# A decoder layer on eight cores: context keys and the last turned queries written by VectorE, biases as 33-row fp32r matmuls, a context load in two parts and a new order

## The chip, the cores and the metric

One Trainium2 chip, eight cores, each with its own engines: TensorE (PE, matmuls into PSUM), VectorE (DVE), ScalarE (ACT), GpSimd (POOL) and SyncE (SP, which here issues the DMAs). Every core computes one of the eight batch elements and nothing passes between them. The metric is the device time of the slowest core in microseconds; the median of three runs of the kernel before is 69.72 us (69.57 to 69.76).

## The reference

Per core, x is 256 tokens of 256 features in fp32. Three blocks follow one another, each closed by a layer norm:

```
# 1. self-attention: 16 heads of 16, 4 key/value groups, rotary, causal
q = x @ Wq + bq;  k = x @ Wk + bk;  v = x @ Wv + bv
x = LN(x + softmax(causal(rope(q) @ rope(k).T / 4)) @ v @ Wo + bo)
# 2. cross-attention to 64 context tokens: 16 heads of 16
q = x @ Wq.T + bq;  k = ctx @ Wk.T + bk;  v = ctx @ Wv.T + bv
p = softmax(clip(where(mask, q @ k.T / 4, -1e4), -50, 50))
d = clip(residual_scale, 0, 0.3) * (p @ v @ Wo.T + bo)
x = LN(x + LN(d) * gamma + beta)
# 3. ffn: shared expert plus a weight from the two largest gate logits
y = relu(x @ up) ** 2 @ down + (x @ expert) * sum(top2(x @ gate))
x = LN(x + LN(y) * gamma + beta)
```

## The kernel before, in words

Tokens are two tiles of 128 (`t` = 0, 1), features two chunks of 128 (`c`), the four key groups two pairs (`gp`). Every engine has a program of its own, written out by hand as a list of calls (TensorE from L740, ScalarE from L965, VectorE from L1267, POOL from L299); the engines meet only by semaphores, and each works its list strictly in order. So a call that waits holds all calls below it.

Self-attention. `project_qkv` makes queries, keys and values in four PSUM banks; `bias_rows` (L442) adds the bias there, as a matmul of a 128-row matrix whose first row is ones with a 128-row matrix whose first row is the bias, both fp32. ScalarE copies the banks (`keep_qkv`), VectorE and POOL rotate (`turn_cos`, `turn_sin`, `turned`, `turn_add`). Keys and queries are split in a rounded part and a rest (`split_hi` on ScalarE, `split_lo` on VectorE) and stacked along the contraction, so that a single fp32r matmul keeps nearly fp32 precision. `turn_k` and `turn_q` turn the stacks by identity matmuls, and `keep_k` and `keep_q` on ScalarE copy them back to `kz` and `qT`.

Twelve score tiles are made twice. First with queries as rows (`scores_for_max`), for VectorE's `row_max`, which writes each query's maximum into the stack; then the queries are turned again with it (`turn_q_max` into `bank_kt`, copied by ScalarE's `keep_q_max`), and `scores` gives keys as rows with the maximum already taken off; ScalarE's `exps` follows, and on diagonal tiles POOL's `causal`. Tiles 0 to 3 are those of token tile 0, tiles 4 to 11 those of tile 1; tiles 8 to 11 need the last turned queries, `keep_q_max(1, 1)`. `sums` and `values` multiply by ones and by v, VectorE's `inverse_sums` (reciprocals) and `weighted` divide, `residual_out` adds x plus bias through identity matmuls, `project_out` is the output projection, then statistics, spread and norm give `x1`.

Cross-attention. `project_ctx` (L464) makes context keys and values in one call, in two parts of `bank_warm`. ScalarE's `keep_ctx_keys` (L899) writes the keys in `k_bd`, four pieces of 128x64 with bias and a parity mask as scale; VectorE's `keep_ctx_values` the values. `turn_x1` and `keep_features` give x1 with features as rows, `project_xq` the queries, `cross_scores`, `cross_exps` (ScalarE), `clip` (VectorE), `cross_sums`, `cross_values`, `bias_xout` (L666, two identity matmuls for the rounded bias and its rest), `project_xout`.

FFN. `ffn_up`, `relu` and `square_high` on ScalarE, `square_units` on VectorE, `ffn_down_hi` and `ffn_down_lo` with weights split in `wdn_hi` (ScalarE's `down_high`) and `wdn_lo` (POOL's `down_low`); `expert` makes expert output and gate logits. `keep_warm(n)` issues n fillers on TensorE.

One helper `copy` on ScalarE (L857) stands for many calls, so rows are told apart by their tiles.

## Time and profile before

| | |
|---|---|
| median of the runs | 69.72 us |
| the profiled execution | 70.18 us, span 68.5 us on core 0 (cores: 67.5 to 68.5) |
| PE busy | 59.6 us, 87% of the span |
| DVE busy | 47.8 us, 70% |
| ACT busy | 34.4 us, 50% |
| POOL busy | 30.4 us, 44% |
| chain that ended last, by engine | PE 57%, ACT 17%, DVE 15%, issue 4% |
| HBM read | 5.68 MB, all loads landed by slice 14 of 40 |
| granted TensorE clock | full in slices 1 to 38, half in the last two |

The busy time is an average over stages: an engine at 50% can be the only one that counts in one of them. The chain names what the end of the program waited for, step by step back to its start; the timeline gives start and duration of each group of instructions and, in brackets, the idle time before it and what ended it. A duration holds the drain of an instruction, so the next of the same engine can start 0.05 to 0.15 us before it ends; what an instruction costs its queue is the distance between two starts.

### The profile page before, as it was taken

How to read it: one execution, taken by the hardware profiler on the slowest of the kernel's cores; microseconds unless marked ns; L12 is line 12 of the kernel's file. 1: busy time of each engine (PE TensorE's matmuls, PEld its weight loads, DVE VectorE, ACT ScalarE, POOL GpSimd, SP SyncE). 2: the span in 40 equal slices, each digit the busy share in tenths (PEclk: the TensorE clock that was granted, in tenths of full speed). 3: DMA queues.
4: the chain of work that ended last, by engine and by line, in shares of the span. 5: the costliest groups of instructions: out<-in, count | busy, mean ns of one | idle time of the engine just before them, and what ended most of it. 6: DMA issues, size and time to landing. Idle time of an engine off the chain costs nothing.

```text
span 68.5 us, 1581 instructions; the slowest of 8 cores (67.5 to 68.5 us)
## 1 busy us (share of the span) xinstructions
PE 59.6 (87%) x565; PEld 48.8 (71%) x565; DVE 47.8 (70%) x140; ACT 34.4 (50%) x82; POOL 30.4 (44%) x58
## 2 busy tenths in 40 slices
PE   1999999999998999998998988989999999995000
PEld 1999999798764547545567856969998999993000
DVE  3770667799999047377798677783888729988840
ACT  0600286949589999995170034219359456220010
POOL 5910343000049995969204540397339991033200
PEclk9999999999999999999999999999999999999955
DMA  0779999999995100000000000000000000000012
GB/s 0 205 220 192 267 263 291 316 314 324 334 344 220 43 5 0 0 10 0 0 0 0 14 0 0 0 0 10 0 0 0 0 0 0 0 0 0 0 66 87
DMA packets 1593, 6.04 MB, mean 88 GB/s; under 512 B 177, under 2 KB 690, under 8 KB 1330
## 3 DMA queue, kind: packets, MB, share of 16 engines
q1 hardware_dynamic: 1584, 5.94, 28.7%
q8 instruction: 4, 0.07, 0.4%
q14 instruction: 3, 0.02, 0.1%
q10 hardware_dynamic: 2, 0.00, 0.0%
HBM read 5.68 MB, written 0.26 MB: 87 GB/s over the span
## 4 chain that ended last, share of the span: by engine, by line
PE 57%; ACT 17%; DVE 15%; issue 4%; POOLq 1%; POOL 1%; DVEq 0%
PE bank_warm L428 7%; ACT probs L916 6%; PE tile_a L703 6%; PE tile_b L703 5%; PE tile_b L594 3%; ACT wdn_hi L857 3%; PE tile_a L528 3%; DVE bn L1109 2%; PE bank_s L551 2%; PE tile_a L455 2%; PE tile_b L528 2%; PE bank_s L455 2%; ACT k_bd L904 2%; PE bank_s L647 2%; DVE sx L1158 2%
## 5 line engine op out<-in xcount | busy, mean ns | idle before, releaser
L338 POOL TENSOR_SCALAR_AFFINE_SELECT probs<-probs 128x512 f32<-128x512 f32 x8 | 5.0, 634 | 9.5 <-ACT probs L916 9.4
L428 PE MATMUL bank_warm<-warm 128*128 128x128 bf16 x55 | 5.3, 273 | 1.4 <-DVE warm L1267 1.4
L349 POOL TENSOR_TENSOR wdn_lo<-wdn,wdn_hi 128x256 fp32r<-128x256 f32 x8 | 6.3, 812 | 0.5 <-ACT wdn_hi L857 0.5
L916 ACT ACTIVATE probs<-bank_s 128x512 f32<-128x512 f32 x10 | 5.7, 603 | 1.2 <-PE bank_s L551 1.1
L330 POOL TENSOR_TENSOR rstd_r<-mv_r,neghalf 128x1 f32<-128x1 f32 x4 | 2.2, 550 | 8.4 <-DVE mv_r L1120 8.3
L428 PEld LDWEIGHTS bank_warm<-warm 128*128 128x128 bf16 x55 | 4.6, 126 | 1.6 <-DVE warm L1267 1.4
L1162 DVE RECIPROCAL rec<-tile_b 128x128 f32<-128x128 f32 x4 | 3.7, 940 | 2.8 <-PE tile_b L560 2.8
L373 POOL TENSOR_TENSOR x_beta<-x,late 128x256 f32<-128x256 f32 x4 | 2.9, 731 | 3.4 <-DVE x L1128 3.4
L1103 DVE TENSOR_REDUCE q_stk<-tile_a 128x2 fp32r<-128x512 f32 (+1 forms) x6 | 4.1, 689 | 0.4
L319 POOL TENSOR_TENSOR rot_s<-qk,first 128x96 f32<-128x96 f32 (+1 forms) x4 | 1.9, 466 | 5.6 <-ACT qk L857 5.6
L551 PE MATMUL bank_s<-qT,kz 128*128 128x512 f32 x10 | 4.2, 456 | 0.2 <-ACT probs L916 0.2
L1103 DVE TENSOR_REDUCE q_stk<-tile_b 128x2 fp32r<-128x512 f32 (+1 forms) x6 | 4.1, 688 | 0.0
L703 PE MATMUL tile_a<-x2T,wup 128*128 128x128 f32 x32 | 4.0, 278 | 0.0
L703 PEld LDWEIGHTS tile_a<-x2T,wup 128*128 128x128 f32 x32 | 3.8, 192 | 0.2 <-ACT x2T L857 0.2
L703 PE MATMUL tile_b<-x2T,wup 128*128 128x128 f32 x32 | 3.9, 275 | 0.0
L1109 DVE BATCH_NORM_STATS2 bn<-tile_b 128x6 f32<-128x256 f32 x4 | 1.7, 430 | 2.9 <-PE tile_b L594 2.9
L703 PEld LDWEIGHTS tile_b<-x2T,wup 128*128 128x128 f32 x32 | 3.7, 192 | 0.0
L1047 DVE TENSOR_TENSOR rot_c<-qk,first 128x192 f32<-128x192 f32 (+1 forms) x4 | 1.3, 352 | 2.7 <-ACT qk L857 2.7
L560 PE MATMUL tile_b<-probs,ones_pad 128*32 128x256 f32 x48 | 3.2, 385 | 0.0
L560 PE MATMUL tile_a<-probs,v_pad 128*32 128x256 f32 x48 | 3.2, 381 | 0.0
L349 POOL TENSOR_TENSOR h_lo<-probs,h_hi 128x256 fp32r<-128x256 f32 x4 | 2.8, 736 | 0.0
L528 PE MATMUL tile_a<-kz,qT 128*128 128x256 f32 (+1 forms) x8 | 2.8, 386 | 0.0
(200 smaller groups left out, 183.3 us busy)
## 6 DMA issues: line engine op xcount, KB each, us to landing
wup<-up_dram SPq DMA_DIRECT2D x1, 1024.0 KB, 15.9
wdn<-down_dram SPq DMA_DIRECT2D x1, 1024.0 KB, 18.1
late<-late_dram SPq DMA_DIRECT2D x1, 776.0 KB, 14.6
proj<-proj_dram SPq DMA_DIRECT2D x1, 768.0 KB, 11.4
ctx_pack<-ctx_dram SPq DMA_DIRECT2D x1, 643.5 KB, 7.9
early<-early_dram SPq DMA_DIRECT2D x1, 640.5 KB, 9.8
first<-first_dram SPq DMA_DIRECT2D x1, 352.0 KB, 3.4
out_dram<-out_sb SPq DMA_DIRECT2D x2, 128.0 KB, 2.2
```

What stands on the lines that cost most here:

```text
L338: pool.affine_select(out=tile, in_=tile, compare_op=ALU.is_ge, fill=0.0, base=0, pattern=[[0, R], [1, P]], channel_multiplier=-1)._wait_ge ...
L349: return pool.tensor_tensor(lo, whole, hi.bitcast(F32), ALU.subtract)
L373: pool.tensor_tensor(dst[:, t, :], src[:, t, :], row(beta), ALU.add)._wait_ge(done, t + 1).then_inc(dst_done, 1)
L428: filler = nc.tensor.matmul(bank_warm[:, 0:P], warm[:, :], warm[:, :], start=True, stop=True)
L528: part = nc.tensor.matmul(blocks[:, 2 * i:2 * i + 2, :], qT[:, gp, t, r * P:(r + 1) * P], kz[:, 2 * gp:2 * gp + 2, 0:keys], start=(i == 0) ...
L551: nc.tensor.matmul(out_bank[:, :], kz[:, g, kt * P:(kt + 1) * P], qT[:, g // 2, t, :], start=True, stop=True)._wait_ge(qmT_kept, 2 * t + g ...
L560: last = nc.tensor.matmul(out_bank[PAIR * g:PAIR * (g + 1), 0:C * P].rearrange("p (c q) -> p c q", q=P), weights(kt, g)[:, DH * (1 - odd): ...
L703: last = nc.tensor.matmul(up_units(t, j, j + 1), wup[:, c, j * P:(j + 1) * P], x2T[:, t, c, :], start=(c == 0), stop=(c == C - 1))
L916: nc.scalar.activation(probs[:, g, t + kt, :], exp_banks[n][:, :], ACT.Exp, scale=SCALE)._wait_ge(st_done, n + 1).then_inc(exp_done, 1)
L1103: nc.vector.tensor_reduce(q_stk[:, t, first:first + heads, AT_MAX], max_banks[n][:, :].rearrange("p (r k) -> p r k", k=keys), AX.X, ALU.ma ...
L1109: sums = nc.vector.bn_stats(bn[:, NORMS.index(name), t, 0:6], rows_of(name, t))
L1162: nc.vector.reciprocal(rec[:, t, c, :], tile_b[t][:, c * P:(c + 1) * P])._wait_ge(sum_done, t + 1).then_inc(rec_done, 1)
```

## The change

- The four key writes of the context go from ScalarE to VectorE, behind the first norm; the copy of the last turned queries (`keep_q_max(1, 1)`) also goes to VectorE, among the reciprocals.
- The context load is two DMAs: keys' part with columns and mask, then `early`, then the values' part. `project_ctx(False)` makes the keys where all was made before, one query turn earlier; `project_ctx(True)` the values behind the first output projection.
- The bias is loaded to rows 0 and 32 of a 33-row tile. VectorE rounds both and writes the rest over row 32; `bias_rows` is one fp32r matmul of 33 rows, with ones in rows 0 and 32. It waits for VectorE's two instructions instead of the DMA. `bias_xout` is made in the same way, one matmul instead of two.
- All five lists have a new order. On TensorE the first sums and values come ahead of score tiles 4 to 7, both `expert` calls ahead of `ffn_down_lo(0, 0)`, and six of the fillers go ahead of the second cross bias. On POOL more of `down_low` comes before the cross-attention.

The core of the diff (the order of POOL's, ScalarE's and VectorE's lists is shown in part, by rows further down):

```diff
-        ctx_pack = sb("ctx_pack", [P, C * 2 * S2 + 2 * C * D + 6 + 1])
+        ctx_k = sb("ctx_k", [P, C * S2 + C * D + 6 + 1])
+        ctx_v = sb("ctx_v", [P, C * 2 * S2 + C * D])
...
-        bias_w = sb("bias_w", [P, QKV])
-        ones_k = sb("ones_k", [P, P])
+        bias_b = sb("bias_b", [LOW + 1, QKV])
+        bias_r = sb("bias_r", [LOW + 1, QKV], F32R)
+        ones_r = sb("ones_r", [LOW + 1, P], F32R)
...
-            sp.dma_start(ctx_pack[:, :], ctx_d).then_inc(ctx_in, 16)
+            sp.dma_start(ctx_k[:, :], ctx_k_d).then_inc(ctx_k_in, 16)
             sp.dma_start(early[:, :], early_d).then_inc(early_in, 16)
+            sp.dma_start(ctx_v[:, :], ctx_v_d).then_inc(ctx_v_in, 16)
...
-                bias = nc.tensor.matmul(qkv_banks[t][part][:, 0:PART], ones_k[:, :],
-                                        bias_w[:, part * PART:(part + 1) * PART], start=not closes, stop=closes)
+                bias = nc.tensor.matmul(qkv_banks[t][part][:, 0:PART], ones_r[:, :],
+                                        bias_r[:, part * PART:(part + 1) * PART], start=not closes, stop=closes)
                 if closes:
-                    bias._wait_ge(bias_in, 16)
+                    bias._wait_ge(bias_lo_done, 1)
...
-                add_rows(t, bo_hi[:, :], bo_lo[:, :], xexp_done, 4 * t + 2)
+                nc.tensor.matmul(tile_b[t][:, 0:D], ones_r[:, :], bo_r[:, :], start=True,
+                                 stop=False)._wait_ge(xexp_done, 4 * t + 2)
...
+            def bias_parts():
+                nc.vector.tensor_copy(bias_r[:, :], bias_b[:, :])._wait_ge(bias_in, 16).then_inc(bias_hi_done, 1)
+                nc.vector.tensor_tensor(bias_r[LOW:LOW + 1, :], bias_b[LOW:LOW + 1, :],
+                                        bias_r[LOW:LOW + 1, :].bitcast(F32),
+                                        ALU.subtract)._wait_ge(bias_hi_done, 1).then_inc(bias_lo_done, 1)
...
+            def keep_q_max_v(t, gp):
+                nc.vector.tensor_copy(qT[:, gp, t, :], bank_kt[:, :])._wait_ge(qmT_done, 2 * t + gp + 1).then_inc(qmT_kept, 1)
+
+            def keep_ctx_keys():
+                dve.wait_ge(small_set, 1)
+                for c in range(C):
+                    for odd in range(2):
+                        last = nc.vector.tensor_scalar(k_bd[:, c, odd * S2:(odd + 1) * S2],
+                                                       bank_ctx_k[:, c * S2:(c + 1) * S2], cols[:, 4 + odd:5 + odd],
+                                                       bk_half[:, odd, c:c + 1], ALU.mult, ALU.add)
...
-            turn_cos(0, 0)
+            bias_parts()
+            turn_sin(0, 0)
```

TensorE's list from the first projection to the first scores. `bias_w` and `bias_r` are the bias, `tile_a`, `tile_b` and `bank_s` PSUM banks, `bank_warm` holds the context. Before:

```order
L455 MATMUL tile_a<-first 128x192 x2
L446 MATMUL tile_a<-bias_w,ones_k 128x192
L446 MATMUL tile_b<-bias_w,ones_k 128x192
L446 MATMUL bank_s_0<-bias_w,ones_k 128x192
L455 MATMUL tile_b<-second,first 128x192 x2
L446 MATMUL bank_s_1<-bias_w,ones_k 128x192
L455 MATMUL bank_s_0<-first,third 128x192 x2
L455 MATMUL bank_s_1<-second,third 128x192 x2
L486 MATMUL bank_kt<-ident_r,k_stk 128x128 x2
L496 MATMUL tile_a<-ident_r,q_stk 128x128 x4
L496 MATMUL tile_b<-ident_r,q_stk 128x128 x4
L468 MATMUL bank_warm<-ctx_pack 128x64 x4
```

And in the changed kernel:

```order
L458 MATMUL tile_a<-first 128x192 x2
L449 MATMUL tile_a<-bias_r,ones_r 128x192
L449 MATMUL tile_b<-bias_r,ones_r 128x192
L449 MATMUL bank_s_0<-bias_r,ones_r 128x192
L449 MATMUL bank_s_1<-bias_r,ones_r 128x192
L458 MATMUL tile_b<-second,first 128x192 x2
L458 MATMUL bank_s_0<-first,third 128x192 x2
L458 MATMUL bank_s_1<-second,third 128x192 x2
L493 MATMUL bank_kt<-ident_r,k_stk 128x128 x2
L503 MATMUL tile_a<-ident_r,q_stk 128x128 x4
L471 MATMUL bank_warm<-ctx_k 128x64 x4
L535 MATMUL tile_a<-kz,qT 128x256 x2
```

All four bias matmuls now stand ahead of the second projection, and the first scores come before the second query turn.

ScalarE's list from the fifth score tile (the second row of `probs<-bank_s_0` here) to x1 with features as rows (`x1T`). Before:

```order
L857 ACTIVATE qT<-bank_kt 128x512
L904 ACTIVATE k_bd<-bank_warm,bk_half,ctx_pack 128x64 x4
L857 ACTIVATE xbo_hi<-x_bo 128x256
L916 ACTIVATE probs<-bank_s_0 128x512
L916 ACTIVATE probs<-bank_s_1 128x512
L916 ACTIVATE probs<-tile_a 128x512
L916 ACTIVATE probs<-tile_b 128x512
L857 ACTIVATE xbo_hi<-x_bo 128x256
L857 ACTIVATE bo_hi<-bo_rs 128x256
L916 ACTIVATE probs<-bank_s_0 128x512
L916 ACTIVATE probs<-bank_s_1 128x512
L857 ACTIVATE weg_hi<-late 128x528
```

In the changed kernel, from the copy of the third turned queries on:

```order
L865 ACTIVATE qT<-bank_kt 128x512
L865 ACTIVATE weg_hi<-late 128x528
L865 ACTIVATE xbo_hi<-x_bo 128x256 x2
L912 ACTIVATE probs<-bank_s_0 128x512
L912 ACTIVATE probs<-bank_s_1 128x512
L912 ACTIVATE probs<-bank_s_0 128x512
L912 ACTIVATE probs<-bank_s_1 128x512
L912 ACTIVATE probs<-tile_a 128x512
L912 ACTIVATE probs<-tile_b 128x512
L912 ACTIVATE probs<-bank_s_0 128x512
L865 ACTIVATE wdn_hi<-wdn 128x512 x2
L912 ACTIVATE probs<-bank_s_1 128x512
```

The key writes and a copy of turned queries are gone; `x1T` follows with two `wdn_hi` copies behind it, where all four stood ahead of it.

VectorE's list from the last row maximum to the first reciprocal of token tile 1. Before:

```order
L1103 TENSOR_REDUCE q_stk<-tile_b 128x2
L1162 RECIPROCAL rec<-tile_b 128x128 x2
L1177 TENSOR_TENSOR attnT<-tile_a,rec 128x128 x2
L1109 BN_STATS bn<-tile_b 128x6
L1120 BN_AGGR mv_r<-bn 128x2
L1128 TENSOR_SCALAR x<-tile_b,mv_r,rstd_r 128x256
L1260 TENSOR_SCALAR xwo_rs<-proj,rs 128x512
L1094 TENSOR_TENSOR v_bd<-bank_warm,early 64x4x2x8 x4
L1162 RECIPROCAL rec<-tile_b 128x128
```

In the changed kernel:

```order
L1117 TENSOR_REDUCE q_stk<-tile_b 128x2
L1275 TENSOR_SCALAR xwo_rs<-proj,rs 128x512
L1176 RECIPROCAL rec<-tile_b 128x128 x2
L1191 TENSOR_TENSOR attnT<-tile_a,rec 128x128
L1084 CAST qT<-bank_kt 128x512
L1191 TENSOR_TENSOR attnT<-tile_a,rec 128x128
L1279 TENSOR_SCALAR bo_rs<-early,rs 128x256
L1123 BN_STATS bn<-tile_b 128x6
L1134 BN_AGGR mv_r<-bn 128x2
L1142 TENSOR_SCALAR x<-tile_b,mv_r,rstd_r 128x256
L1090 TENSOR_SCALAR k_bd<-bank_warm,ctx_k,bk_half 128x64 x4
L1108 TENSOR_TENSOR v_bd<-bank_warm,early 64x4x2x8 x4
```

The copy `qT<-bank_kt` and the four `k_bd` are new there, and `xwo_rs` moved ahead of the reciprocals.

## Rows read from the trace of the kernel before

**Rows 1.** Busy us (x instructions) by stretch: PE, PEld, DVE, ACT, POOL; clock, DMA, GB/s

```profile
21.40:31.50 10.10, 9.89 (x102) 5.29 (x101) 5.51 (x14) 10.04 (x23) 8.52 (x13) 1.00 0.07 27
31.50:46.20 14.70, 13.31 (x204) 10.11 (x203) 11.75 (x31) 3.98 (x13) 6.14 (x11) 1.00 0.01 2
```

**Rows 2.** The chain that ended last, in order of time: start, us, what

```profile
6.25 0.64 PE tile_a L446 x2
...
8.49 0.33 PE bank_s L446 x2
...
12.35 0.92 PE bank_warm L473 x4
...
21.11 0.24 PE bank_s L551
...
23.69 1.28 ACT k_bd L904 x4
...
29.37 2.08 ACT wdn_hi L857 x4
...
32.48 0.45 PE tile_a L612 x4
32.93 1.00 PE tile_a L560 x16
...
38.09 0.12 PE tile_b L591
...
43.33 0.80 PE bank_warm L428 x14
```

**Rows 3.** Timeline of VectorE: start, us, instruction, out<-in, count, idle before

```profile
4.77 0.21 DVE L1289 CAST ident_r<-ident 128x128 fp32r<-128x128 f32 x1
...
7.29 0.36 DVE L1047 TENSOR_TENSOR rot_c<-qk,first 128x192 f32<-128x192 f32 x1 [2.31 <-ACT qk L857]
...
13.99 0.69 DVE L1103 TENSOR_REDUCE q_stk<-tile_a 128x4 fp32r<-128x512 f32 x1
14.60 0.68 DVE L1103 TENSOR_REDUCE q_stk<-tile_b 128x4 fp32r<-128x512 f32 x1
...
21.76 0.68 DVE L1103 TENSOR_REDUCE q_stk<-tile_b 128x2 fp32r<-128x512 f32 x1
```

**Rows 4.** Timeline of ScalarE, 8.5 to 13.6 us

```profile
8.53 0.33 ACT L857 ACTIVATE qk<-tile_b 128x192 f32<-128x192 f32 x1 [1.27 <-PE tile_b L455]
...
10.93 0.60 ACT L857 ACTIVATE qT<-tile_a 128x512 fp32r<-128x512 f32 x1 [0.29 <-PE tile_a L496]
11.81 0.31 ACT L857 ACTIVATE k_stk<-qk_rot 128x128 fp32r<-128x128 f32 x1 [0.29 <-DVE qk_rot L1066]
...
12.80 0.72 ACT L857 ACTIVATE q_stk<-qk_rot 128x256 fp32r<-128x256 f32 x2
```

**Rows 5.** Timeline of VectorE, behind the last maximum

```profile
24.91 1.77 DVE L1162 RECIPROCAL rec<-tile_b 128x128 f32<-128x128 f32 x2 [2.47 <-PE tile_b L560]
26.60 0.42 DVE L1177 TENSOR_TENSOR attnT<-tile_a,rec 128x128 f32<-128x128 f32 x2
...
29.93 0.48 DVE L1260 TENSOR_SCALAR xwo_rs<-proj,rs 128x512 f32<-128x512 f32 x1
...
32.97 0.35 DVE L1150 TENSOR_SCALAR qxT<-tile_a,ctx_pack 128x128 f32<-128x128 f32 x1 [0.44 <-PE tile_a L612]
...
34.48 0.42 DVE L1209 TENSOR_TENSOR bo_lo<-bo_rs,bo_hi 128x256 fp32r<-128x256 f32 x1
35.02 1.18 DVE L1158 TENSOR_SCALAR sx<-sx,hi_clip 128x256 f32<-128x256 f32 x4
...
50.98 0.85 DVE L1205 TENSOR_TENSOR x2T_lo<-x2T,x2T_hi 128x256 fp32r<-128x256 f32 x1
```

**Rows 6.** Timeline of TensorE (one row) and of POOL (one row)

```profile
27.08 1.03 PE L594 MATMUL tile_b<-proj,attnT 128*128 128x256 f32 x4
...
29.96 3.10 POOL L349 TENSOR_TENSOR wdn_lo<-wdn,wdn_hi 128x256 fp32r<-128x256 f32 x4 [0.53 <-ACT wdn_hi L857]
```

More of the change, by code:

```diff
@@ L462, in project_qkv, with project_ctx @@
                     tokens.then_inc(qkv_done, 1)
-            def project_ctx():
-                for oc in range(C):
-                    for c in range(C):
-                        part = nc.tensor.matmul(bank_ctx_k[:, oc * S2:(oc + 1) * S2], xwk[:, c, oc * P:(oc + 1) * P],
-                                         ctxT[:, c, 0:S2], start=(c == 0), stop=(c == C - 1))
-                        if oc == 0 and c == 0:
-                            part._wait_ge(ctx_in, 16)
-                for c in range(C):
-                    last = nc.tensor.matmul(bank_ctx_v, ctxT[:, c, :], xwv[:, c, :],
-                                            start=(c == 0), stop=(c == C - 1))
-                last.then_inc(ctx_done, 1)
+            def project_ctx(values):
+                if not values:
+                    for oc in range(C):
+                        for c in range(C):
+                            part = nc.tensor.matmul(bank_ctx_k[:, oc * S2:(oc + 1) * S2],
+                                                    xwk[:, c, oc * P:(oc + 1) * P], ctxT_k[:, c, :],
+                                                    start=(c == 0), stop=(c == C - 1))
+                            if oc == 0 and c == 0:
+                                part._wait_ge(ctx_k_in, 16)
+                else:
+                    for c in range(C):
+                        last = nc.tensor.matmul(bank_ctx_v, ctxT_v[:, c, :], xwv[:, c, :],
+                                                start=(c == 0), stop=(c == C - 1))
+                        if c == 0:
+                            last._wait_ge(ctx_v_in, 16)
+                    last.then_inc(ctx_done, 1)
             def turn_k(t):
@@ L758, in _ @@
             turn_q(1, 1)
+            turn_q_max(0, 0)
             scores_for_max(3)
-            turn_q_max(0, 0)
             scores_for_max(4)
             scores_for_max(5)
-            scores_for_max(6)
             scores(0)
             turn_q_max(0, 1)
+            scores_for_max(6)
+            scores(1)
             scores_for_max(7)
+            scores(2)
             scores_for_max(8)
-            scores(1)
-            scores(2)
+            scores(3)
             scores_for_max(9)
+            scores_for_max(10)
+            scores_for_max(11)
             turn_q_max(1, 0)
-            scores_for_max(10)
-            scores(3)
-            scores_for_max(11)
+            sums(0, 0)
+            values(0, 0)
             scores(4)
@@ L778, in _ @@
             scores(6)
+            residual_out(0)
             scores(7)
-            sums(0, 0)
-            values(0, 0)
             scores(8)
@@ L897, in keep_q @@
                 copy(qT[:, gp, t, :], bank_q[gp][:, :])._wait_ge(qT_done, 2 * t + gp + 1).then_inc(qT_kept, 1)
-            def keep_ctx_keys():
-                act.wait_ge(small_set, 1)
-                for c in range(C):
-                    for odd in range(2):
-                        last = nc.scalar.activation(k_bd[:, c, odd * S2:(odd + 1) * S2],
-                                                    bank_ctx_k[:, c * S2:(c + 1) * S2], ACT.Identity,
-                                                    bias=bk_half[:, odd, c:c + 1], scale=cols[:, 4 + odd:5 + odd])
-                        if c == 0 and odd == 0:
-                            last._wait_ge(ctx_done, 1)
-                last.then_inc(kbd_done, 1)
             def keep_q_max(t, gp):
@@ L970, in _ @@
             keep_qkv(1, 0)
+            keep_qkv(1, 1)
+            keep_k(0)
+            keep_q(0, 0)
             split_hi(0, 1)
-            keep_qkv(1, 1)
-            keep_q(0, 0)
             split_k_hi(1)
-            keep_k(0)
             split_hi(1, 0)
```

155 lines of the change are left out of this document (80 added, 75 removed).

## The prediction

> **What bounds the kernel now.** I read the table of busy time by stretch first, then the chain that ended last in order of time, then each engine's timeline around the changed instructions. From 21.4 to 31.5 us ScalarE is busy 10.04 of 10.10 us [rows 1]: that stretch is ScalarE's queue and nothing else. In the chain the reader is to see two of its blocks that nothing near them needs at once: the four context-key writes (1.28 us) and the four `wdn_hi` copies (2.08 us), which end at 31.45 and only then let the copy of x1T begin [rows 2]. From 31.5 to 46.2 us no engine is full; there the chain passes between TensorE, VectorE and ScalarE [rows 1]. Ahead of 21.4 us there are two stages. Until 13.99 us the first queries and keys are projected, rotated, split and turned; then VectorE takes 12 row maxima, from 13.99 to 21.76 + 0.68 = 22.44 us, one every 0.61 us when it is fed [rows 3].
>
> The profiled execution took 70.18 us with a span of 68.5, so 1.7 us lie around the span; the median of the timed runs is 69.72, 0.46 lower. The sum is made on the trace and its difference then taken from 69.72.
>
> **Part 1: the biases.** Each of the four fp32 bias matmuls over 192 columns is two passes. In the chain the first takes 0.64 us and the last 0.33 [rows 2]; the second is like the first and the third like the last. So the matmuls ahead of about 7.3 us run at half the later rate, as 1.2 GHz against 2.4, although the column of the granted clock stands at full. Together 0.64 + 0.64 + 0.33 + 0.33 = 1.94 us. The new one, fp32r in one pass, is not in the trace; the nearest row is a 256-column fp32r matmul of 0.12 us at the later rate [rows 2]. Lower bound 0.09 (its 192 columns at full rate), upper bound 0.32 (half of 0.64, as if nothing but the second pass went). I take 0.18, twice the lower one, since all four fall in the slow stretch: 0.7 us for four. So the first group closes 0.64 - 0.18 = 0.46 us sooner, and the second group starts 1.94 - 0.33 - 0.7 = 0.9 us sooner, of which I give 0.3 back because its own two matmuls then still run partly at the slow rate: 0.6 us at ScalarE's copy of 8.53 [rows 4].
>
> The price is a new wait. TensorE now waits for two VectorE instructions that follow the bias DMA. VectorE ends its `ident_r` cast at 4.77 + 0.21 = 4.98 [rows 3], plus 0.17 for one memset more: 5.15. The cast of 384 columns lies between 0.21 (the one of 128) and 0.63 (three of it), I take 0.45; the subtraction of 384 columns, from 0.36 for 192 [rows 3] and 0.42 for 256 [rows 5], is 0.54 by the slope and 0.84 at most. That ends near 6.2, and TensorE comes to its first bias at 6.25 [rows 2]: hidden, with 0.1 to spare. At the upper ends it is 6.65 and 0.4 us late, and all behind it, since the first group, the rotation and the turns queue there.
>
> **Part 2: ScalarE's order until the first maximum.** Between 8.53 and 13.52 (12.80 + 0.72) ScalarE handles eleven things and stands idle 0.29 us before the copy at 10.93 and 0.29 before the split at 11.81 [rows 4]. The new order puts the second `qk` copy, `keep_k(0)` and `keep_q(0,0)` where it waited for rotations. I count the 0.6 us of part 1 and these 0.58: the splits end 1.2 us sooner, and the first maximum moves from 13.99 to 12.8. The key half of the context moved past one query turn; its load is now half as long, so it needs no wait. The maxima are fed much as before, so I leave the stage at 22.44 - 13.99 = 8.45 us; last maximum done at 21.25. Its lower bound is 12 x 0.61 + 0.6 for the small ones between = 7.9.
>
> **Part 3: from the last maximum to the cross scores.** VectorE now runs `xwo_rs` (0.48, of which 0.41 until the next starts), two reciprocals (1.77, 1.70 until the next), one product of the two (0.42 for two: 0.15) and then the copy of the last turned queries [rows 5]. The copy reads 512 columns of PSUM; the nearest row is a maximum over 512 columns of PSUM, 0.68 [rows 3]; bounds 0.5 and 0.95. 21.25 + 0.41 + 1.70 + 0.15 + 0.69 = 24.2. Four score matmuls wait for it (0.24 each [rows 2]): 25.2. Behind them TensorE has work in one piece: two output projections (1.03 with its drain, 0.9 without [rows 6]) 26.1; the context values, moved here, 0.92 [rows 2] 27.0; sums 0.9, values 1.0, x1 turned 0.2, sums 0.9, the cross queries 2 x 0.45, values 1.0 [rows 2], together 4.9: 31.9. In the trace the same point is 32.93 + 1.00 = 33.93. That is -2.0 us. ScalarE is off the path there: it lost 1.28 and one queries' copy, does `weg_hi` and `xbo_hi` while it waits for the fifth score tile, and has two of four `wdn_hi` copies behind x1T. What is late next is TensorE. The normalization of x1 hides behind the context values, sums and values (2.8 us of TensorE); POOL's diagonals must be done before the sums.
>
> The key writes on VectorE, four of 128x64 from PSUM, have as nearest row 0.35 for 128x128 with a bias [rows 5]: 0.27 each, 0.8 in all, at most 1.3 as on ScalarE. They stand behind the first x1 and ahead of the context values, and the reciprocal after them waits for TensorE's sums until about 30.0. Hidden; if they took 1.3 or more, the reciprocal and then the cross queries' copy come up to 0.5 us late.
>
> **Part 4: middle and tail.** The chain from the clips to the last up-projection keeps its order. 14 fillers take 0.80 us ahead of the second cross sums [rows 2]; with six of them moved ahead of the bias they fall into the wait for it: -0.15. One bias matmul instead of two, twice 0.12, lies in waits: 0. VectorE's square ahead of `second_norm(1)` adds 0.1; `routed_lo` earlier takes 0.1 off. But POOL now works on four to six `wdn_lo` (3.10 for four [rows 6]) up to about 33.5, just when the clips start, at 35.02 - 1.9 = 33.1. The trace shows what that costs: an fp32r rest of 256 columns takes VectorE 0.42 us alone and 0.85 with POOL at work [rows 5]. One such collision, 0.4, with a chance of a half: +0.2, bounds 0 and 0.75. The Trainium skill has this as a lock: in "SBUF — State Buffer" (section "SBUF: two separate sides") a VectorE instruction with two SBUF inputs, or in a two-port mode, and a GpSimd instruction take one shared port pair in turns, whole instructions at a time. By that rule each collision is paid in full; what that makes of the time is rival F.
>
> **Sum:** -2.0 - 0.15 + 0 + 0.2 = about -1.9, 70.18 to 68.3 on the profiled scale and 69.72 to 67.8 on that of the runs.
>
> **Rivals.**
> A, the forecast, -1.5 to -2.4 (67.3 to 68.2).
> B, part 1 turns against itself: the bias lands late or the two VectorE instructions take their upper ends, and VectorE's new queue (maxima, `xwo_rs`, reciprocals, copy) adds another 0.3. For it: the spare is 0.1 us. Against: the trace shows no wait for the bias DMA. 0.4 + 0.3 + 0.3 of clips dearer: -0.9, 68.8.
> F, the collisions in full: two `wdn_lo` of 3.10 / 4 = 0.78 us lie over the clips and hold them up nearly two times, less what overlaps anyway: +0.75 instead of +0.2, -1.35, 68.4. For it: 0.42 against 0.85 [rows 5]. Against: POOL's end at 33.5 is near the clips' start at 33.1, and a little earlier it misses them.
> C, more than forecast: the maxima run at 0.61 throughout (-0.6) and scores come sooner: -2.7, 67.0. For it: ScalarE and TensorE both lose work in that stage; against: each tile waits for the maximum of the one two or four before it to free its bank.
> D, no change: VectorE's copy alone lets score tiles 8 to 11 go, behind two reciprocals; if also x1 comes late behind POOL's diagonals, TensorE's one piece has a hole of 1 to 2 us: 69.7.
> E, slower: TensorE's clock. Its order now has short holes between 9 and 14 us and around 23 us, where it waits for ScalarE's splits and VectorE's copy. The price is in the trace: the first stretch, where matmuls run at half rate, has 0.64 for what later takes 0.33 [rows 2]. If the rate falls for about 3.5 us of TensorE work, it adds 3.3: -1.9 + 3.3, 71.1. It decides from 1.9 us of work on. Against it: the present order has holes too and the granted clock is 1.00 in both stretches of [rows 1] and full in every slice of the profile's page until the last two. The Trainium skill, "TensorE: Matmul & The Clock Gate" (part 1, on the clock gate), says that the throttled state is the default and activity releases it; the trace agrees for the start, by the durations of [rows 2], not by the clock column.
>
> **Chances.** A 0.46, B 0.16, F 0.10, C 0.08, D 0.08, E 0.12. Within 0.3% is +-0.2 us, about what a measurement of this kernel can tell from no change: three quarters of D, 0.06. Faster: A, B, F, C and a little of D, 0.81; slower: E and a little of D, 0.13. The likeliest is 67.8. The range leaves out E, D and half of C: 66.9 to 69.3.
>
> **What would show it.** Right: first maximum near 12.8 and last near 21.2; ScalarE idle before the fifth exponential; the last turned queries' copy on VectorE ending near 24.2; the first cross scores near 32; from there all shifted alike. Part 1 wrong: TensorE idle before its first bias. Part 3 wrong: holes in TensorE between 25 and 32, or key writes over 1.3 us that end the wait of a reciprocal. Part 4 wrong: clips longer than 1.18 for four [rows 5]. The whole is wrong if the clock column falls below 1 before 60 us.

## The result: slower, because one core in four lags

The changed kernel takes 71.06 us (median of 6 runs, 70.21 to 75.9) against 69.74 us of the kernel before beside it (6 runs, 69.57 to 69.82); the ratio is 1.0106, 95% interval 1.006 to 1.0153. The forecast was 67.8 us and a range from 66.9 to 69.3, so it was wrong, and in its sign too.

The spans of the cores tell at once that there are two groups. This is the view of the cores for the profiled execution of the changed kernel (span, mean granted TensorE clock):

```profile
core 0: 67.2 us, clock 0.982
core 1: 67.0 us, clock 0.972
core 2: 66.7 us, clock 0.987
core 3: 69.8 us, clock 0.987
core 4: 66.4 us, clock 0.976
core 5: 68.6 us, clock 0.976
core 6: 66.4 us, clock 0.993
core 7: 68.4 us, clock 0.976
```

Five cores have 66.4 to 67.2 us, about 1.2 less than the 67.5 to 68.5 of the eight cores before. Three have 68.4 to 69.8. In this execution the mean clock doesn't tell them apart. The metric is the slowest core, and over the six runs 12 of 48 core spans are more than 1 us above the median of 67.1, at least one in every run, and not always on the same cores. I call them late cores. Before, 1 of 508 core spans was late (64 executions beside the experiments, median 67.7). In some executions of many kernels one or more cores show a mean clock of 0.82 to 0.90 and take 71 to 74.5 us; those cores are in none of the counts, those executions in none of the medians below unless it is said, and the ratios leave out every execution far above its kernel's fastest, so that they say too little where late cores are many.

Where a late core loses its time the chain of waits shows. Here it is of the changed kernel until the first score tile, first for core 0 (span 67.2), then for core 5 (68.6); columns as in [rows 2]:

```profile
4.87 1.39 PE tile_a L458 x4
6.26 0.52 PE tile_a L449
6.78 0.14 PE tile_b L449
6.92 0.22 PE bank_s L449 x2
7.14 0.85 PE tile_b L458 x4
7.99 1.31 PE bank_s L458 x8
...
11.32 0.47 PE tile_a L535 x2
```

```profile
4.88 1.39 PE tile_a L458 x4
6.27 0.47 PE tile_a L449
6.74 0.21 PE tile_b L449
6.95 0.43 PE bank_s L449 x2
7.38 1.58 PE tile_b L458 x4
8.96 2.22 PE bank_s L458 x8
...
13.16 0.47 PE tile_a L535 x2
```

Both run the same instructions, both in step until 6.27. Then the four matmuls of the second group take 0.85 us on the one and 1.58 on the other, the eight behind them 1.31 and 2.22. Core 5's TensorE goes on at half rate, as at 1.2 GHz, where core 0's has gone over to 2.4 GHz. The rise comes on core 5 near 10.6 us: until then one of its matmuls over 192 columns and 128 rows starts every 0.32 us, behind it every 0.16 or 0.17. From its first score tile on, core 5 runs 1.84 us behind core 0, and is as far behind at its last output tile. Core 7 is the same; core 3 also got its first load 0.7 us late and rises near 13.2.

By the starts of the matmuls, the rise came between about 5 and 7.4 us on all eight cores of the kernel before, by 7.2 on five cores of the changed one, and at 10.5 to 13.2 on the three late ones. The Trainium skill, "TensorE: Matmul & The Clock Gate" (part 1, on the clock gate), says that activity releases the throttle and that the number of slow matmuls at the start differs between runs of one kernel. The trace agrees: 5 to 7.4 us is such a spread, and in the kernel before it did little harm.

On the ordinary cores the rest went in the foretold direction. VectorE on core 0 of the changed kernel, which answers to [rows 3] and [rows 5]:

```profile
12.46 0.69 DVE L1117 TENSOR_REDUCE q_stk<-tile_a 128x4 fp32r<-128x512 f32 x1
...
15.70 0.69 DVE L1117 TENSOR_REDUCE q_stk<-tile_b 128x4 fp32r<-128x512 f32 x1 [0.60 <-PE tile_b L539]
...
20.60 0.68 DVE L1117 TENSOR_REDUCE q_stk<-tile_b 128x2 fp32r<-128x512 f32 x1
21.20 0.48 DVE L1275 TENSOR_SCALAR xwo_rs<-proj,rs 128x512 f32<-128x512 f32 x1
...
23.43 0.69 DVE L1084 CAST qT<-bank_kt 128x512 fp32r<-128x512 f32 x1
```

First maximum at 12.46 (before 13.99), last done at 21.28 (22.44), the new copy done at 24.12.

### The profile page after: what moved, and what is told of

It reads as the page before. It is cut to its first block, busy times and chain, and to the rows that moved or that the text cites. A ratio compares the mean times of both kernels' runs of the same rounds, so it can differ in the third digit from the quotient of the medians.

```text
span 69.8 us, 1572 instructions; the slowest of 8 cores (66.4 to 69.8 us)
## 1 busy us (share of the span) xinstructions
PE 61.0 (87%) x559; PEld 49.9 (72%) x559; DVE 50.1 (72%) x148; ACT 33.3 (48%) x77; POOL 30.5 (44%) x58
## 4 chain that ended last, share of the span: by engine, by line
PE 66%; DVE 16%; DMA 6%; POOL 2%; issue 2%; ACT 1%; POOLq 1%; DVEq 0%
DMA first<-first_dram 6%; PE tile_a L710 5%; PE tile_b L710 5%; PE tile_b L601 4%; PE tile_b L567 4%; PE bank_s L558 4%; PE bank_s L458 4%; DVE sx L1172 3%; PE bank_warm L723 3%; DVE bn L1123 3%; PE tile_a L535 3%; PE tile_a L567 2%; PE tile_a L458 2%; PE tile_b L458 2%; PE bank_kt L503 2%
## 5 line engine op out<-in xcount | busy, mean ns | idle before, releaser
L352 POOL TENSOR_TENSOR wdn_lo<-wdn,wdn_hi 128x256 fp32r<-128x256 f32 x8 | 5.8, 753 | 0.0
L352 POOL TENSOR_TENSOR h_lo<-probs,h_hi 128x256 fp32r<-128x256 f32 x4 | 3.3, 824 | 2.1 <-ACT h_hi L951 2.1
L865 ACT ACTIVATE x1T<-tile_a 128x256 f32<-128x256 f32 x2 | 0.8, 383 | 5.2 <-PE tile_a L436 5.2
L333 POOL TENSOR_TENSOR rstd_delta<-mv_delta,neghalf 128x1 f32<-128x1 f32 x2 | 1.1, 548 | 4.7 <-DVE mv_delta L1134 4.7
```

The costliest lines, as they stand in the source:

```text
L333: pool.tensor_tensor(rstd[name][:, t:t + 1], mv[name][:, t, 1:2], neghalf[:, :], ALU.pow)._wait_ge(mv_done[name], t + 1).then_inc(rstd_don ...
L352: return pool.tensor_tensor(lo, whole, hi.bitcast(F32), ALU.subtract)
```

## The experiments

Two theories stood after the trace. Hole: TensorE's new idle time ahead of its first bias matmul lets the half rate go on. Work: the new bias matmuls, one pass over 33 rows where two passes over 128 stood, are too little beside it. A third, that late transfers alone do it, was the rival. The first set crosses the two. The kernel before had 69.8 to 69.9 us beside each set.

**e1_fill4.** The changed kernel, with the hole filled:

```diff
             project_qkv(0, 0)
+            keep_warm(4)
             bias_rows(0, 0)
```

> The changed kernel with four 128-column bf16 fillers between the first projection and its bias matmul. In the trace of the changed kernel the cores whose matmuls reach the full rate by 7 us have spans of 66.4 to 67.2 us, and three cores whose matmuls stay at half rate until 10.4 to 11.9 us have 68.4 to 69.8; the same two groups stand in the spans of its other runs (12 of 48 core spans are over 68.2 us). Theory H (the hole): it is TensorE's idle stretch while it waits for the two bias parts (0.34 to 0.95 us ahead of the first bias matmul on three cores, 0 to 0.1 on the others by the modelled ends, 0.3 by the starts) that lets the half rate go on. With the hole filled no core span is over 1 us above the median, the slowest core has 67.5 to 67.8 and the time is 69.0 to 69.3 us. Theory W (too little work: one fp32r pass with 33 rows where two passes with 128 rows stood): fillers are work of another kind ahead of it, 0.43 us; strays remain, fewer perhaps (4 to 12 of 48), time 70 to 71. Theory L (late transfers only: the core with the first load at 5.35 us is a stray, the other two strays are not late): strays remain at 12 of 48, 71 us.

Measured: 68.91 us (6 executions, 68.63 to 69.36), ratio 0.9877 (0.9835 to 0.9918), late cores 0 of 52. So the late cores can be made to go, and what is left is a faster kernel than both. It fits Hole and Work, and refutes the late transfers.

**e2_zero_rows.** No wait, small matmuls (the biases are left out):

```diff
-                bias = nc.tensor.matmul(..., ones_r[:, :], bias_r[:, part * PART:(part + 1) * PART], ...)
+                bias = nc.tensor.matmul(..., ones_r[:, :], kz[0:LOW + 1, 1:G:2, 0:PART // 2], ...)
-                    bias._wait_ge(bias_lo_done, 1)
+                    bias._wait_ge(kz_zero, 1)
```

> The changed kernel with the four bias matmuls of the projections reading 33 rows of zeros that are there long before (the biases are left out; VectorE still makes the bias parts). So TensorE does not wait, and its bias matmuls are as small as in the changed kernel: no hole, little work. Theory H: no strays (0 to 2 of 48), slowest core 67.1 to 67.5, time 68.7 to 69.0 us. Theory W: strays as in the changed kernel or more (12 or more of 48), time 70.2 to 71.5. Theory L: 12 of 48, 70.5 to 71.

Measured: 70.13 us (11 executions), ratio 1.0048 (1.0019 to 1.0077), late cores 18 of 100. Next to no hole, and late all the same: Hole alone has fallen.

**e3_fp32_bias.** The changed kernel's order with the old biases:

```diff
-                bias = nc.tensor.matmul(..., ones_r[:, :], bias_r[:, part * PART:(part + 1) * PART], ...)
+                bias = nc.tensor.matmul(..., ones_k[:, :], bias_w[:, part * PART:(part + 1) * PART], ...)
-                    bias._wait_ge(bias_lo_done, 1)
+                    bias._wait_ge(bias_in, 16)
...
-            bias_parts()
```

> The changed kernel, its order too, with the four bias matmuls of the projections as before: fp32 in two passes over 128 rows, waiting for the load alone, and no bias parts on VectorE. No hole, much work. Theories H and W: no strays; the ordinary core is later than in the changed kernel by 1.94 - 0.7 of bias matmuls less the 0.3 us hole, 0.6 to 0.9 us, span 67.2 to 68.0, time 69.2 to 69.7 us. Theory L: 12 of 48 strays, 71.5. If it comes to 69.2 or less, the order and VectorE's copies alone are worth 0.5 us or more against the kernel before.

Measured: 69.03 us (7 executions), ratio 0.9896 (0.9863 to 0.9929), late cores 0 of 90. So the new order and VectorE's copies alone are worth 0.8 us, and the new biases, at their best (68.91 in e1, fillers included), another 0.1, which the spread of the executions doesn't set apart from nothing (68.63 to 69.36 against 68.85 to 69.45).

**e4_fp32_bias_late.** As e3, but the first bias matmul waits for the same two VectorE instructions:

```diff
-                    bias._wait_ge(bias_in, 16)
+                    bias._wait_ge(bias_lo_done, 1)
```

> As the one before (fp32, two passes, 128 rows), but TensorE's first bias matmul waits for the same two VectorE instructions as in the changed kernel (they write a buffer that nobody reads there). A hole, much work. Theory H: strays as in the changed kernel (a quarter of the core spans over 1 us above the median), time 70.5 to 71.8. Theory W: no strays, and only the hole of 0.3 us more than the kernel without it: 69.5 to 70.0 us. Theory L: strays in all four kernels of this set.

Measured: 69.72 us (12 executions), ratio 0.9985 (0.996 to 1.001), late cores 2 of 96. A hole with full matmuls behind it leaves few cores late, no more than 0 of 90 can be told from; by itself it costs 0.7 us, twice what was expected. But this hole is longer than that of the changed kernel. `ones_k` takes two memsets more on VectorE, so its bias parts begin at 5.63 instead of 5.23 to 5.41, and TensorE's first bias at 6.61 instead of about 6.22; in e3 it was 5.94, the mean of eight cores. So 0.7 us is the price of this hole; the shorter one of the changed kernel should cost less.

That leaves what about the small matmuls counts, their rows or their time. In the second set three kernels belong to that and one to VectorE's copy.

**e5_rows128.** One pass, 128 rows, with the wait:

```diff
-        bias_r = sb("bias_r", [LOW + 1, QKV], F32R)
-        ones_r = sb("ones_r", [LOW + 1, P], F32R)
+        bias_r = sb("bias_r", [P, QKV], F32R)
+        ones_r = sb("ones_r", [P, P], F32R)
```

> The changed kernel with the bias matmuls over 128 rows instead of 33 (the added rows are zeros), still fp32r in one pass, still waiting for the two VectorE instructions. So far, of the core spans outside disturbed dies, over 1 us above their kernel's median are: changed kernel 12 of 48; bias matmuls as small but without the wait 15 of 88; fp32 in two passes over 128 rows without the wait 0 of 56, with the wait 2 of 96; the changed kernel with four fillers ahead 0 of 48; the kernel before 1 of 224. Theory W is left, in two forms. Rows: the 33 rows are what leaves the half rate on; with 128 rows the late cores are gone or nearly (0 to 4%), slowest core 67.3 to 67.8, time 68.9 to 69.4 us. Time: it is how long TensorE streams there (one pass, 0.7 us for four, where two passes took 1.9), whatever the rows; then 15 to 30% late cores as in the changed kernel, time 70.2 to 71.3 us.

Measured: 75.21 us, with two to four cores at a clock of 0.82 to 0.84 in all seven executions. Of the 32 other core spans 1 is late, which speaks for Rows, but the time tells nothing; the kernel was run again as e13.

**e6_fp32_rows33.** Two passes, 33 rows, no wait:

```diff
-                bias = nc.tensor.matmul(..., ones_k[:, :], bias_w[:, part * PART:(part + 1) * PART], ...)
+                bias = nc.tensor.matmul(..., ones_k[0:LOW + 1, :],
+                                        bias_w[0:LOW + 1, part * PART:(part + 1) * PART], ...)
```

> The changed kernel's order with the fp32 two-pass bias matmuls as in the kernel before, without the wait for VectorE, but over 33 rows instead of 128. Rows: late cores (over 1 us above the median) in 10 to 30% of the core spans, time 70.3 to 71.5 us. Time: none, as with 128 rows (0 to 2%), time 69.0 to 69.5 us.

Measured: three executions at 69.0 to 69.3 us and three at 72.3 to 72.6; late cores 4 of 48, by 3.5 to 3.9 us. With 128 rows it was 0 of 90. Fewer than Rows foretold, more than Time did.

**e7_before_new_bias.** The kernel before, with the new biases only: the load of two rows, the two VectorE instructions behind VectorE's wait for the first load, and

```diff
-                bias = nc.tensor.matmul(..., ones_k[:, :], bias_w[:, part * PART:(part + 1) * PART], ...)
+                bias = nc.tensor.matmul(..., ones_r[:, :], bias_r[:, part * PART:(part + 1) * PART], ...)
```

> The kernel before with nothing changed but the biases of the first projections: the load of two rows, the two VectorE instructions and the four fp32r matmuls of 33 rows. Its TensorE order has one bias matmul less ahead of the second projection group. Theory W: late cores appear here too, 15 to 30% of the core spans at 1.3 to 3.5 us above the others, which themselves are 0.3 to 0.6 us earlier than in the kernel before: span 67.2 for most, 69 to 70.5 for the late ones, time 70.5 to 72 us. Rival (the new order's wait at 9 to 14 us is what does it, not the biases): no late cores, time 69.2 to 69.7 us.

Measured: 72.65 us (5 executions), ratio 1.0304 (1.0238 to 1.0371), late cores 16 of 47. The new biases (their load, their wait and their matmuls together) make cores late, with or without the new order. And a second thing came up, on VectorE of its core 1:

```profile
6.20 0.35 DVE L1294 CAST h_hi<-bias_b 33x384 fp32r<-33x384 f32 x1 [0.88 <-DMA bias_b<-b_qkv_dram]
6.58 0.55 DVE L1295 TENSOR_TENSOR h_hi<-bias_b,h_hi 1x384 fp32r<-1x384 f32 x1
```

The bias load of two rows landed near 6.2 us there, so VectorE stood idle and TensorE waited 1.91 us ahead of its first bias; on cores 4, 5 and 7 the cast also began late, at 5.79 to 6.25. In the profiles of the changed kernel this was seen on one core of sixteen only.

**e8_fill4_act_copy.** e1 with the last turned queries copied by ScalarE:

```diff
             exps(5)
+            keep_q_max(1, 1)
             exps(6)
...
-            keep_q_max_v(1, 1)
```

> The changed kernel with the four fillers, and with the copy of the last turned queries back on ScalarE, behind the sixth exponential; the rest of the new order and the key writes on VectorE stay. It tells what VectorE's copy is worth on the ordinary core. The prediction's step (the copy on VectorE ends at 24.2 where ScalarE's would come behind the fifth and sixth exponential): ScalarE takes 0.69 us more in a stretch in which it is the bound, so 0.3 to 0.7 us later than with the fillers alone, 69.2 to 69.7 us. Rival (either engine has room there): within 0.15 us, 68.8 to 69.1. Rival (the VectorE copy costs more than it gives, as it stands behind two reciprocals): 0.2 us sooner, 68.7. No late cores in any case.

Measured: 69.29 us (7 executions), ratio 0.9942 (0.992 to 0.9964), against 68.91 for e1; median span 67.5 against 67.0. So VectorE's copy is worth 0.4 to 0.5 us, as the step had it. One of 62 cores is late all the same (69.5 us), where none was expected.

The third set counts the changed kernel again and moves the added work about.

**e12_changed_again.** No edit.

> The changed kernel as it is, on the same chip and beside the same runs of the kernel before as the next three, since so far its late cores were counted in six runs only. If the late cores belong to the kernel and not to those runs: 15 to 35% of the core spans over 1 us above the median, time 70.2 to 71.5 us. If they do not: under 5%, 69.0 us.

Measured: 70.42, 71.07 and 71.18 us, ratio 1.0146 (1.0083 to 1.0209), late cores 12 of 42. With the first six runs that is 24 of 90.

**e9_real_work.** Real matmuls instead of fillers:

```diff
             project_qkv(0, 0)
+            project_qkv(0, 1, [0])
             bias_rows(0, 0)
...
-            project_qkv(0, 1)
+            project_qkv(0, 1, [1])
```

> The changed kernel with no fillers; instead the first half of the second projection group (one chunk, two passes of 192 columns over 128 rows, 0.64 us at half rate) stands between the first projection and its bias matmul. Theory W: that is work enough at that place, so no late cores, and nothing is added to TensorE. Its first bias matmul comes 0.3 us later than in the changed kernel, the second group 0.3 us sooner: span 66.8 for the ordinary core, time 68.6 to 69.0 us, up to 0.3 below the one with four fillers. Rival: it is the sum of TensorE's work until about 7 us that counts, and this only moves some of it, so 5 to 20% late cores, 69.8 to 70.8 us.

Measured: 69.10 us (6 executions, 68.82 to 70.2), ratio 0.9891 (0.9861 to 0.992), late cores 1 of 48. It cures as fillers do, and isn't the 0.3 us faster that was hoped.

**e10_fill4_behind.** The fillers behind the four bias matmuls:

```diff
             bias_rows(1, 1)
+            keep_warm(4)
             project_qkv(0, 1)
```

> The changed kernel with four fillers behind the four bias matmuls instead of ahead of them: the wait stays, work is added. If the fillers helped by filling the wait: 15 to 30% late cores, 70.3 to 71.3 us. If any work added until 7 us helps: under 5% late cores; the ordinary core is 0.2 to 0.4 us later than in the changed kernel, 69.1 to 69.5 us.

Measured: 70.27 and 70.33 us, late cores 10 of 52. The same fillers at the other place cure little or nothing (10 of 52 can't be told from 24 of 90). TensorE of its late core 1 shows why:

```profile
4.66 1.59 PE L458 MATMUL tile_a<-first 128*128 128x192 f32 x4
6.21 0.53 PE L449 MATMUL tile_a<-bias_r,ones_r 33*128 33x192 f32 x1
6.54 0.41 PE L449 MATMUL tile_b<-bias_r,ones_r 33*128 33x192 f32 x1
6.75 0.63 PE L449 MATMUL bank_s<-bias_r,ones_r 33*128 33x192 f32 x2
7.31 0.61 PE L431 MATMUL bank_warm<-warm 128*128 128x128 bf16 x4
7.71 1.59 PE L458 MATMUL tile_b<-second,first 128*128 128x192 f32 x4
```

They start at 7.31, where the latest rises of the kernel before had come; here it has already failed to come, and it comes near 10.4. By this pair of kernels, what counts is what TensorE did ahead of that.

**e11_fill8.** Eight fillers ahead of the first bias:

```diff
             project_qkv(0, 0)
+            keep_warm(8)
             bias_rows(0, 0)
```

> The changed kernel with eight fillers ahead of the first bias matmul. On cores at half rate there they take 0.86 us, of which 0.3 lie in the wait: the first bias matmul comes 0.5 us late, 0.4 later than with four, less where the rate has risen by then. No late cores; time 69.1 to 69.5 us. If the order's waits at 9 to 14 us hide that, 68.9 as with four.

Measured: 68.83, 68.99 and 69.20 us, late cores 0 of 42. No better than four, and no dearer either.

Two runs settled rows against time.

**e13_rows128_again.** e5 once more.

> The kernel with 128 rows and one pass once more (it waits for VectorE as the changed kernel does), because in every execution of it so far two to four cores ran at a granted clock of 0.83. Rows: 0 to 5% of the cores outside those at 0.83 are over 1 us above the median, and the executions without such cores take 68.8 to 69.3 us. Time: 15 to 30% and 70.2 to 71.3 us. So far 1 of 32.

Measured: 69.53 us (5 executions; 69.03 to 71.03), late cores 4 of 46, by 1.2 to 2.7 us. With e5 that is 5 of 78, between the two expectations, nearer to Rows. The first bias starts at 6.23 us on six of the eight traced cores, as in the changed kernel, and the next follow after 0.11 us at full rate, as those of 33 rows do; the 95 added rows are zeros. So 5 of 78 against 24 of 90 is the effect of the rows alone.

**e14_fp32_rows33_late.** e4 with 33 rows:

```diff
-                bias = nc.tensor.matmul(..., ones_k[:, :], bias_w[:, part * PART:(part + 1) * PART], ...)
+                bias = nc.tensor.matmul(..., ones_k[0:LOW + 1, :],
+                                        bias_w[0:LOW + 1, part * PART:(part + 1) * PART], ...)
```

> Two passes over 33 rows, with the wait for VectorE: the cell that is missing between two passes over 128 rows with the wait (2 of 96 late) and one pass over 33 rows with the wait (24 of 90 late in two sets of runs). Rows: 15% late cores or more, time 70.5 us or more. Time: under 5%, time 69.5 to 70.0 us. Both count a little: 5 to 15%.

Measured: 72.63 us (6 executions), ratio 1.0409 (1.039 to 1.0428). Its ordinary cores have 67.6 to 68.1 (median 67.8), and 28 of 48 are over 1 us above that. Its only difference from e4 (2 of 96) is 33 rows instead of 128: the same instructions at the same places, the same two passes. TensorE of e4 on core 0 first, then of e14 on cores 5 and 3:

```profile
6.62 0.60 PE L451 MATMUL tile_a<-bias_w,ones_k 128*128 128x192 f32 x2 [0.35 <-DVE xwo_rs L1043]
7.06 0.49 PE L451 MATMUL tile_b<-bias_w,ones_k 128*128 128x192 f32 x2
8.03 0.81 PE L460 MATMUL tile_b<-second,first 128*128 128x192 f32 x4
8.68 0.81 PE L460 MATMUL bank_s<-first,third 128*128 128x192 f32 x4
```

```profile
6.61 1.01 PE L451 MATMUL tile_a<-bias_w,ones_k 33*128 33x192 f32 x2 [0.36 <-DVE xwo_rs L1043]
8.06 1.48 PE L451 MATMUL bank_s<-bias_w,ones_k 33*128 33x192 f32 x4
9.47 1.65 PE L460 MATMUL tile_b<-second,first 128*128 128x192 f32 x4
12.19 1.49 PE L460 MATMUL bank_s<-second,third 128*128 128x192 f32 x4
...
6.60 0.59 PE L451 MATMUL tile_a<-bias_w,ones_k 33*128 33x192 f32 x2 [0.75 <-DVE xwo_rs L1043]
7.03 0.48 PE L451 MATMUL tile_b<-bias_w,ones_k 33*128 33x192 f32 x2
7.36 1.12 PE L451 MATMUL bank_s<-bias_w,ones_k 33*128 33x192 f32 x4
8.41 1.65 PE L460 MATMUL tile_b<-second,first 128*128 128x192 f32 x4
11.13 0.82 PE L460 MATMUL bank_s<-second,third 128*128 128x192 f32 x4
```

Core 5 has not risen by 6.6 us and stays at half rate until about 13.6. Core 3 had risen (two passes in 0.43 us, 6.60 to 7.03), and fell back while the 33-row matmuls ran: four of 128 rows take 1.65 us from 8.41. Core 3's fall stands in the clock column. These are stretches of its TensorE (busy us and instructions, clock, DMA, GB/s):

```profile
7.00:8.00 1.00, 1.00 (x8) 0.86 0.97 341
8.00:9.00 1.00, 1.00 (x4) 0.50 0.96 304
11.00:12.00 1.00, 1.00 (x9) 0.93 1.02 311
```

For core 5, at half rate from the start, the same column says 1.00 in each of these stretches. So late cores are of two kinds, and the mean clock of a core tells them apart: of this execution's six, core 5 and core 6 (a late rise) have 0.981 and 0.984, and the four that rose and fell back 0.950 to 0.958. In all the runs no ordinary core is below 0.967. By this mark 22 of the 28 late cores of e14 had fallen back, and 6 of the 24 of the changed kernel (0.948 to 0.958); of those six there is no trace.

A shorter time of small matmuls can't be the cause, since here they last longest and it is worst.

All in one table (late: over 1 us above the kernel's ordinary cores; low clock: those of them with a mean clock of 0.96 or less, as of a fall; the first bias on a core that waits starts near 6.2 us, in e4 and e14 at 6.6):

| kernel | passes x rows | TensorE waits | us | late cores | low clock |
|---|---|---|---|---|---|
| before | 2 x 128 | no | 69.8 | 1 of 508 | 0 |
| changed, and e12 | 1 x 33 | to 6.2 | 71.1 | 24 of 90 | 6 |
| e2 | 1 x 33 | no | 70.13 | 18 of 100 | 2 |
| e5, e13 | 1 x 128 | to 6.2 | 69.53 | 5 of 78 | 2 |
| e3 | 2 x 128 | no | 69.03 | 0 of 90 | 0 |
| e4 | 2 x 128 | to 6.6 | 69.72 | 2 of 96 | 0 |
| e6 | 2 x 33 | no | 69.2 or 72.5 | 4 of 48 | 0 |
| e14 | 2 x 33 | to 6.6 | 72.63 | 28 of 48 | 22 |
| e7: before, new biases | 1 x 33 | 6.2 to 7.2 | 72.65 | 16 of 47 | 10 |
| e1, e11: fillers ahead | 1 x 33 | filled | 68.91, 68.99 | 0 of 94 | 0 |
| e8: fillers, ScalarE's copy | 1 x 33 | filled | 69.29 | 1 of 62 | 1 |
| e9: real work ahead | 1 x 33 | partly | 69.10 | 1 of 48 | 1 |
| e10: fillers behind | 1 x 33 | to 6.2 | 70.3 | 10 of 52 | 0 |

Which core is late can be seen in the profiles of the four kernels in the new order with 1 x 33 and nothing ahead of it (changed, e12, e2, e10). On 14 of their 32 cores TensorE was still at half rate at the last matmul of the first projection. Nine of these are late, and one of the other 18, which fell back later. In e7 it was otherwise: both late cores of its profile (1 and 7) had risen there, and fell back behind waits of 1.9 and 1.5 us for the late bias load. In the kernel before six of eight cores were at half rate there, and with full matmuls behind it all had risen by 7.4 us.

## Why the prediction was wrong, point by point

**The step that failed** is in part 1 and in rival E together. Part 1 put the four bias matmuls into the half-rate stretch and counted only their durations there, as if that stretch ended where it does in the profile, near 7.3 us, whatever TensorE does in it. The end of that stretch depends on this very work: with 33-row matmuls and a hole in place of full ones it ends 3 to 6 us later on three of the eight traced cores, and one core in four is late. Rival E had the right mechanism, TensorE's clock, at 0.12, but in the wrong place. It looked for a fall in the holes at 9 to 14 and around 23 us; what happened on the traced late cores of the changed kernel is that the rise at the start failed to come, and on six others, by their mean clock, there was a fall. Its price was sized at 3.3 us for 3.5 us of TensorE work, a length with no row behind it. Measured on core 5 it is 0.73 for the second group and 0.91 for the two behind (the chain's 1.58 against 0.85, 2.22 against 1.31), with the biases 1.84 at the first score tile. Its total of 71.1 lies at the measured 71.06 by luck, since the gains it was set against were too large. Its argument against itself, the clock column at 1.00, was no evidence on the start. Here is the table by stretch for core 5 (columns as in [rows 1], with all engines; the clock is the third number from the end):

```profile
7.00:10.50 3.50, 3.50 (x12) 3.33 (x12) 1.92 (x8) 1.17 (x5) 0.77 (x2) 1.00 0.91 291
```

Twelve matmuls in 3.5 us, all at half rate, at a clock of 1.00. The prediction had said so of the first 7 us and then leaned on the column nonetheless. "The whole is wrong if the clock column falls" named a sign that can show a fall (0.50 on core 3 of e14), but not a rise that comes late.

**Part 1, the hidden wait.** That TensorE comes to its first bias at 6.25, with 0.1 to spare, was mis-sized. The 6.25 was the start of a piece of the chain, which counts from the modelled end of the matmuls before it. In the timeline of the same trace the first bias starts earlier:

```profile
6.04 0.85 PE L446 MATMUL tile_a<-bias_w,ones_k 128*128 128x192 f32 x2
```

The bias parts end at 6.20 as foretold, and TensorE's first bias starts at 6.26, so the wait is 0.2 us by the starts (0.14 to 0.37 on seven cores), and the view of the weight loads has it too (core 0):

```profile
6.25 0.28 PEld L449 LDWEIGHTS tile_a<-bias_r,ones_r 33*128 33x128 f32 x1 [0.51 <-DVE bias_r L1040]
```

On core 6, whose rate rose near 4.1 us, it is 0.95. So rival B, the bias late, was partly true; e4 against e3 prices a first bias 0.67 us later at 0.7 us, with full matmuls. (The upper end of the bias parts adds up to 6.62, not 6.65.)

**Part 1, the gain.** 0.46 us at the first group and 0.6 at the second were counted, and 1.2 with part 2. The first maximum moved by 1.53 on core 0 (13.99 to 12.46), more than the 1.2. But core 0 before was one of the cores that rose latest; the eight first maxima before stand at 13.27 to 14.12, the five ordinary ones after at 12.21 to 12.56, so 1.35 between their medians is the fairer figure. What the biases alone are worth at the end is about 0.1 us (e1 against e3, with the fillers of e1 paid). Why so little, when the first maxima of e1 stand 0.45 us ahead of those of e3 (medians of eight cores, 12.33 and 12.78), no run shows.

**Part 2, the maxima.** The stage was left at 8.45 us; it takes 8.82 (12.46 to 21.28), the last done at 21.28 for a foretold 21.25. That agreement is luck, two errors of about 0.35 that cancel: VectorE waits 0.60 us ahead of the fourth maximum, as it starts earlier than TensorE can feed it.

**Part 3** held as far as the copy: done at 24.12 for 24.2, worth 0.4 to 0.5 (e8). Then it was 0.9 too hopeful. First cross scores came at 32.81 on core 0, not 31.9; before they start at 33.86, so the gain is 1.05 and not 2.0. TensorE's own lines there:

```profile
24.89 0.94 PE L558 MATMUL bank_s<-qT,kz 128*128 128x512 f32 x2
25.67 1.02 PE L601 MATMUL tile_b<-proj,attnT 128*128 128x256 f32 x4
26.53 1.03 PE L478 MATMUL bank_warm<-ctx_v 128*128 128x256 f32 x4
27.49 1.07 PE L567 MATMUL tile_b<-probs,ones_pad 128*32 128x256 f32 x16
...
32.81 0.37 PE L642 MATMUL tile_a<-qxT,k_bd 32*128 32x128 f32 x1
```

The projections start at 25.67 for 25.2: the last score tiles wait for ScalarE, which the step had declared off the path. By the order of the program the last one needs a bank whose exponential ends at 25.22, and its weight load starts at 25.33 after 0.38 us of idle time. From the sums at 27.49 to the cross scores it is 5.32 us of work, where the added-up pieces gave 4.9, because the weight loads of the turn of x1 and of the cross queries have 0.41 us of idle time ahead of each. Key writes: 0.34 us each, 1.09 for four, above the 0.8 and under the 1.3 at which they would have mattered.

**Part 4.** From the first cross scores to the last write of an output tile it takes 31.35 us, before 31.70: 0.35 gained for a foretold 0.05 lost. The collision of rival F did not happen; the four clips take 1.16 us, for 1.18 in [rows 5], POOL's `wdn_lo` copies having ended at 33.57 and the clips starting at 33.99.

**The sum without late cores.** -1.9 was forecast; with them cured (e1) it is -0.8 to -1.0, 68.91 us. So even that case, A, was double what the kernel gives. The range from 66.9 to 69.3 would have held it, the forecast of 67.8 not.

**What stays open.** The runs show that rows and the long hole together are far worse (28 of 48) than rows alone (4 of 48) or the long hole alone (2 of 96), but not why 33 rows should count. With one pass of 33 rows the short hole may add nothing (24 of 90 against 18 of 100). One pass of 128 rows (5 of 78) has more late cores than two (2 of 96), but so few can't be told apart. The one run of 75.9 us of the changed kernel, with a core at 74.4, has no trace. It is not a fall like that of core 6 of e2, which takes 70.9 us, rose near 5 us and has a clock of 0.50 from about 11.7 to 22: the mean clock of that core is 0.92, and that of the core at 74.4 is 0.984. A late rise would leave such a mean, and so would a late load.

## What to carry to other kernels

While TensorE's clock has not yet risen, its matmuls can't be priced one by one: what stands there also decides when it rises. Replacing full matmuls by thin ones (33 rows) there cost more than it saved, worst with a wait ahead of them, and on some cores of some executions only. So keep such a place full, or put full work (fillers or real) ahead of it, and count the spans of all cores over many executions instead of the slowest of one. Read the rate from the step between matmul starts; the granted clock shows a fall, but not the half rate of the start.

## What was not expected of the hardware

- The same instructions with 33 rows of operands instead of 128 make 28 of 48 cores late instead of 2 of 96 (e14 against e4). In the traced execution two of its late cores stayed at half rate until about 13.6 us, and four, which had risen, went back to it.
- The granted clock stands at 1.00 ahead of the rise, where a matmul of 192 columns takes 0.32 us from start to start instead of 0.16, and at 0.50 in a later fall with the same steps.
- A load of two short rows (3 KB), issued at 1.76 us, was still awaited at 5.56 to 6.25 us on 15 of the 88 cores of the eleven profiled kernels that have it.
